# Layer norms rebuilt on a centering matmul, and four stages run without barriers, in a two-layer hybrid model kernel

## The diff under test

A norm now centers by one matmul with (identity minus mean), squares on ScalarE out of PSUM, takes the variance by one matmul with the mean matrix, so that every partition has it, and forms the factor as exp(-0.5 ln(var + eps)) on ScalarE over 128x512; VectorE multiplies the centered values in PSUM by it. The barriers from narrow attention's end to the experts are gone (8 become 4). Between wide and narrow attention, batch 3 of the first ffn and of norm 2 moves into narrow attention's first pass; norm 3 of batches 0 to 2 runs ahead of the last batch's output projection, and the second ffn takes batch 3 after the others. The gelu MLP takes its batches in pairs, and norm 8 of batches 0 and 1 starts inside it. The first pass uses two pairs of PSUM banks for its first 16 units instead of three pairs in rotation. In the last expert chunk norm 9 copies some centered values and variances out of PSUM. Constant rows of narrow attention are loaded earlier.

```diff
-        def ln_mean(pe, i, c, src):
-            nc.tensor.matmul(ln_banks(i, c)[0], k("mean"), ch(src, c), start=True, stop=True).then_inc(sem("ln_mean"), 1)
+        def ln_center(pe, i, c, src):
+            nc.tensor.matmul(ln_banks(i, c)[0], k("center"), ch(src, c), start=True, stop=True) \
+                .then_inc(sem("ln_cent"), 1)
 
         def ln_var(pe, i, c):
             pe.wait_ge(sem("ln_sq"), ln_at(i, c))
-            for j in range(TPC):
-                last = nc.tensor.matmul(ln_banks(i, c)[1][:, j:j + 1], ln_squares(i, c)[:, j * P:(j + 1) * P],
-                                        k("mean")[:, 0:1], start=True, stop=True)
-            last.then_inc(sem("ln_var"), 1)
-
-        def ln_spread(pe, i, c):
...
+            nc.tensor.matmul(ln_banks(i, c)[1], k("mean"), ln_factor(i, c), start=True, stop=True) \
+                .then_inc(sem("ln_var"), 1)
...
-            nc.scalar.activation(ln_squares(i, c), ch(dst, c), ACT.Square).then_inc(sem("ln_sq"), 1)
+            nc.scalar.activation(ln_factor(i, c), ln_banks(i, c)[0], ACT.Square).then_inc(sem("ln_sq"), 1)
+
+        def ln_log(act, i, c, kept=False):
+            act.wait_ge(sem("ln_var"), ln_at(i, c))
+            nc.scalar.activation(ln_factor(i, c), ln_factor(i, c) if kept else ln_banks(i, c)[1], ACT.Ln, bias=v("eps")) \
+                .then_inc(sem("ln_log"), 1)
 
         def ln_root(act, i, c):
-            act.wait_ge(sem("ln_var"), ln_at(i, c))
-            nc.scalar.activation(dev[:, TPC * c:TPC * (c + 1)], ln_banks(i, c)[1][:, 0:TPC], ACT.Sqrt, bias=v("eps")) \
-                .then_inc(sem("ln_std"), 1)
...
+            act.wait_ge(sem("ln_log"), ln_at(i, c))
+            nc.scalar.activation(ln_factor(i, c), ln_factor(i, c), ACT.Exp, scale=-0.5).then_inc(sem("ln_rec"), 1)
+
+        def ln_roots(act, *chunks):
+            for i, c in chunks:
+                ln_log(act, i, c)
+            for i, c in chunks:
                 ln_root(act, i, c)
...
+            dve.wait_ge(sem("ln_rec"), ln_at(i, c))
+            last = nc.vector.tensor_tensor(ch(dst, c), ch(dst, c) if held else ln_banks(i, c)[0], ln_factor(i, c), ALU.mult)
...
                 for n in range(2 * PAIRS):
                     pass1(n)
...
+                    else:
+                        if n == 0:
+                            mix_rk(pe, 0, 3)
+                        if n == 2:
+                            mix_v(pe, 0, 3)
+                        if n == 5:
+                            pe.wait_ge(sem("x_done"), x_at("mix0", 3))
+                            ln_center(pe, self.ln, 3, x)
+                        if n == 7:
+                            ln_var(pe, self.ln, 3)
+                        if n >= 1:
+                            self.proj_pe(pe, [jobs[self.first + n - 1]])
...
+                if meanwhile:
+                    meanwhile(pe)
                 for half in range(2):
                     project(self.ng // 2 - 1, half)
...
+        def early_norm_pe(pe):
+            pe.wait_ge(att_b.s("exp"), att_b.units)
+            pe.wait_ge(att_b.s("oset"), att_b.ng // 2)
+            for c in range(3):
+                pe.wait_ge(att_b.s("add"), c + 1)
+                ln_center(pe, 3, c, acc_narrow)
+            for c in range(3):
+                ln_var(pe, 3, c)
...
+        def mix_pe(pe):
+            for c in range(3):
+                pe.wait_ge(sem("x_done"), x_at("norm", c))
+                ln_center(pe, 4, c, x)
+            pe.wait_ge(att_b.s("add"), B)
+            ln_center(pe, 3, 3, acc_narrow)
+            for c in range(3):
+                ln_var(pe, 4, c)
+            ln_var(pe, 3, 3)
+            for c in range(3):
+                mix_rk(pe, 1, c)
+            pe.wait_ge(sem("x_done"), x_at("norm", 3))
+            ln_center(pe, 4, 3, x)
+            for c in range(3):
+                mix_v(pe, 1, c)
+            ln_var(pe, 4, 3)
+            mix_rk(pe, 1, 3)
+            mix_v(pe, 1, 3)
...
             for n in range(B * FB):
...
+                fc1(n)
                 if n >= 2:
                     fc2(n - 2)
+                if n == 12:
+                    for c in range(2):
+                        pe.wait_ge(sem("x_done"), x_at("linear", c))
+                        ln_center(pe, 8, c, x)
...
             a_pe(pe)
-            att_b.pe(pe)
+            att_b.pe(pe, early_norm_pe)
+            mix_pe(pe)
+            lin_pe(pe)
+            moe_pe(pe, 0, 8)
             stage_end(pe, 2)
-            ln_pe(pe, 3, acc_narrow)
...
```

More of the change, by code:

```diff
@@ L277, in ln_act @@
[L277 to L289, removed]
@@ new lines, in ln_root, with ln_act @@
+        def ln_root(act, i, c):
+            act.wait_ge(sem("ln_log"), ln_at(i, c))
[4 more added lines that the diff above has]
+            for i, c in chunks:
+                ln_root(act, i, c)
+        def ln_act(act, i):
+            for c in range(B):
+                ln_square(act, i, c)
+            ln_roots(act, *((i, c) for c in range(B)))
@@ L297, in ln_scale, with ln_dve, x_at @@
             last.then_inc(sem("ln_out"), 1)
[L299 to L303, removed]
+        def ln_dve(dve, i, dst, g=None, b=None):
             for c in range(B):
                 ln_scale(dve, i, c, dst, g, b)
+        def x_at(stage, c):
+            return B * ("mix0", "norm", "mix1", "linear", "experts").index(stage) + c + 1
         def conv_dve(dve, dst, src, c, center, left, right, bias):
@@ L868, in a_sp @@
                 if g >= 1:
-                    invert(g - 1)
+                    gather(g - 1)
+                    spread(g - 1)
                 if g + 1 < NGA:
                     shift(g + 1)
-            invert(NGA - 1)
+            sp.wait_ge(sem("a_t"), UNITS * NGA)
+            for m in range(2):
+                att_b.rows(sp, m)
+            gather(NGA - 1)
+            for m in range(2, 4):
+                att_b.rows(sp, m)
+            spread(NGA - 1)
             sp.wait_ge(sem("a_invgot"), 32 * NGA)
@@ L949, in jobs @@
                             for j, (kind, k) in enumerate(which)]
-                return [(kind, k, j if j < first else 6 + (j - first) % 2, which[j - 2] if j >= first + 2 else None)
+                return [(kind, k, (0, 3, 1, 4, 2)[j] if j < first else 6 + (j - first) % 2, which[j - 2] if j >= first + 2 else None)
                         for j, (kind, k) in enumerate(which)]
@@ L1100, in sp @@
                 if not self.masked:
-                    sp.wait_ge(sem("a_t"), UNITS * NGA)
-                    for m in range(4):
-                        self.rows(sp, m)
                     sp.wait_ge(self.s("rows"), self.at("rows", 256))
@@ L1309, in dve @@
                 if self.masked:
-                    ln_center(dve, self.ln, 3, x, xn)
-                self.proj_dve(dve, jobs[self.first:early])
-                if not self.masked:
+                    self.proj_dve(dve, jobs[self.first:early])
+                else:
                     self.scale_dve(dve)
@@ L1315, in dve @@
                     row_max(n)
-                    if self.masked and n == 3:
-                        ln_recip(dve, self.ln, 3)
-                    if self.masked and n == 6:
-                        ln_scale(dve, self.ln, 3, xn)
-                        self.mask_dve(dve, 3, B)
                     if n == PAIRS:
                         turn(0)
-                    if n >= PAIRS:
-                        self.proj_dve(dve, [jobs[early + n - PAIRS]])
+                    if self.masked:
+                        if n == 5:
+                            ln_scale(dve, self.ln, 3, xn)
+                            self.mask_dve(dve, 3, B)
+                        if n >= PAIRS:
+                            self.proj_dve(dve, [jobs[early + n - PAIRS]])
+                    else:
+                        if n >= 1:
+                            self.proj_dve(dve, [jobs[self.first + n - 1]])
+                        if n == 3:
+                            mix_add(dve, 0, 3)
+                        if n == 9:
+                            ln_scale(dve, self.ln, 3, xn)
                 for g in range(self.ng):
@@ L1447, in mix_gate, with mix_act @@
             nc.scalar.activation(pbuf[:, 4 + c, :], pbuf[:, 4 + c, :], ACT.Square).then_inc(sem("mix_sq"), 1)
-        def mix_act(act, r, i):
-            ln_act(act, i, xn)
-            for c in range(B):
-                mix_gate(act, r, c)
+        def mix_act(act):
+            for c in range(3):
+                ln_square(act, 3, c)
+            ln_roots(act, (3, 0), (3, 1), (3, 2))
+            for c in range(3):
+                ln_square(act, 4, c)
+            ln_square(act, 3, 3)
+            ln_roots(act, (4, 0), (4, 1), (4, 2), (3, 3))
+            for c in range(3):
+                mix_gate(act, 1, c)
+            ln_square(act, 4, 3)
+            ln_roots(act, (4, 3))
+            mix_gate(act, 1, 3)
         def mix_rates(dve):
@@ L1470, in mix_add, with mix_dve @@
```

(121 more changed lines are left out.)

307 lines of the change are left out of this document (125 added, 182 removed).

## The program it belongs to

```python
x = x + wide_attention(_layernorm(x))       # 16 heads of 64, 4 key groups
x = x + ffn(_layernorm(x))                  # token shift, sigmoid gate, squared relu
x = x + diff_attention(_layernorm(x))       # 16 heads of 8, two softmaxes, ends in its own norm
x = x + ffn(_layernorm(x))                  # the same weights as above
x = x + linear_attention(_layernorm(x))     # has two norms of its own, ends in a gelu MLP of 512
x = x + experts(_layernorm(x))              # 8 experts of 512, all of them on every token
x = x + masked_attention(_layernorm(x))     # 16 heads of 8
x = x + experts(_layernorm(x))

def _layernorm(x, axis=-1, eps=1e-05):
    m = jnp.mean(x, axis=axis, keepdims=True)
    v = jnp.var(x, axis=axis, keepdims=True)
    return (x - m) / jnp.sqrt(v + eps)
```

## Baseline

| what | before |
|---|---|
| median of 3 runs | 1993.78 us (1983.61 to 1995.31) |
| profiled execution: own time, span | 1993.74 us, 1991.3 us |
| TensorE busy | 1782.9 us (90%) |
| VectorE busy | 1300.3 us (65%) |
| ScalarE busy | 974.7 us (49%) |
| GpSimd busy | 752.7 us (38%) |
| mean granted TensorE clock | 0.93 of full |

### One profiled run, no edit

The page is one execution under the profiler, slowest core; times in us unless marked ns, Lnnn a source line. Parts: engine busy times, 40 slices in busy tenths (PEclk is TensorE's granted clock), DMA queues, the critical chain, the costliest instruction groups (busy, mean ns, idle before and its releaser), DMA issues. The chain is left out here.

```text
span 1991.3 us, 30898 instructions
## 1 busy us (share of the span) xinstructions
PE 1782.9 (90%) x11403; PEld 756.9 (38%) x11514; DVE 1300.3 (65%) x1718; ACT 974.7 (49%) x1388; POOL 752.7 (38%) x885
## 2 busy tenths in 40 slices
PE   6999999998779899998786879999989997799998
PEld 3343434433422222222554444444432222444443
DVE  5677766772578888994469535555568883456554
ACT  4465666554347777777124222333326775233332
POOL 1577777777030111110005005555431111255554
PEclk9899999999879999999678779999988998799999
DMA  5010110000223321110000001111113210010111
GB/s 223 2 24 24 24 24 14 23 24 25 92 83 121 103 59 51 57 59 28 6 1 0 0 15 35 32 32 35 48 59 102 70 56 23 28 32 32 35 33 32
DMA packets 74511, 87.78 MB, mean 44 GB/s; under 512 B 27432, under 2 KB 50352, under 8 KB 74128
## 3 DMA queue, kind: packets, MB, share of 16 engines
q1 hardware_dynamic: 74384, 86.06, 14.0%
HBM read 64.27 MB, written 21.11 MB: 43 GB/s over the span
## 5 line engine op out<-in xcount | busy, mean ns | idle before, releaser
L1286 DVE TENSOR_REDUCE mx_n<-ps 128x2 f32<-128x1024 f32 x384 | 453.7, 1213 | 46.6 <-PE ps L1171 44.0
L1889 POOL TENSOR_TENSOR arena<-pbuf 128x512 bf16<-128x512 f32 x256 | 290.5, 1136 | 272.8 <-DVE pbuf L1833 272.7
L1771 ACT ACTIVATE pbuf<-ps 128x512 f32<-128x512 f32 x256 | 153.0, 598 | 383.4 <-PE ps L1714 373.4
L831 POOL TENSOR_TENSOR arena<-pbuf 128x512 bf16<-128x512 f32 x256 | 266.7, 1055 | 137.3 <-ACT pbuf L618 137.3
L1833 DVE TENSOR_TENSOR pbuf<-pbuf,ps 128x512 f32<-128x512 f32 x256 | 175.3, 685 | 209.5 <-PE ps L1714 161.4
L1273 ACT ACTIVATE pbuf<-ps 128x1024 f32<-128x1024 f32 x258 | 263.2, 1026 | 77.6 <-PE ps L1183 67.6
L1714 PE MATMUL ps<-arena,moe 128*128 128x512 bf16 (+1 forms) x753 | 286.1, 380 | 1.1
L667 DVE TENSOR_REDUCE mx<-ps 128x1 f32<-128x512 f32 x256 | 174.1, 686 | 115.0 <-PE ps L434 113.2
L618 ACT ACTIVATE pbuf<-ps 128x512 f32<-128x512 f32 x256 | 151.9, 597 | 182.7 <-PE ps L494 181.4
L1199 PE MATMUL ps<-pbuf,arena 128*32 128x256 f32 x2064 | 168.0, 399 | 4.3 <-ACT sq L1254 4.1
L1171 PE MATMUL ps<-arena 50*128 50x512 bf16 x768 | 155.2, 402 | 14.8 <-DVE mx_n L1286 11.0
(11 more groups left out here) (250 smaller groups left out, 2854.8 us busy)
## 6 DMA issues: line engine op xcount, KB each, us to landing
arena<-e_w SPq DMA_DIRECT2D x64, 256.0 KB, 3.1
arena<-n_q SPq DMA_DIRECT2D x96, 96.0 KB
arena<-n_k SPq DMA_DIRECT2D x96, 96.0 KB
std<-a_rec SPq DMA_DIRECT2D x32, 256.0 KB, 3.9
moe<-moe_w SPq DMA_DIRECT2D x1, 6144.0 KB, 23.7
std<-n_rec SPq DMA_DIRECT2D x24, 256.0 KB
n_q<-arena SPq DMA_DIRECT2D x8, 384.0 KB, 2.9
n_k<-arena SPq DMA_DIRECT2D x8, 384.0 KB, 3.1
```

The costliest lines, as they stand in the source:

```text
L831: nc.gpsimd.tensor_tensor(p_low[n % P_SLOTS], p_all[n % P_SLOTS], parts(p_all[n % P_SLOTS])[:, :, 1], ALU.subtract).then_inc(sem("a_rest"), 1)
L1286: nc.vector.reduce_max(mx_n[:, g % 2, at:at + 2], self.slot("d", n), AX.X).then_inc(self.s("max"), 1)
L1889: nc.gpsimd.tensor_tensor(hid_rest[n % 4], hid[n % 4], parts(hid[n % 4])[:, :, 1], ALU.subtract) \
```

## On the chip

The kernel now needs 1.3% less time.

The changed kernel takes 1966.37 us (median of 4 runs, 1961.12 to 1971.30) against 1994.55 us (4 runs, 1983.61 to 1996.34): ratio 0.9866, 95% interval 0.9828 to 0.9905. The profiled execution took 1967.34 us, with a span of 1965.4 us where the kernel before has 1991.3.

A forecast was written before the change was run, and what follows sets the result against it. The prediction took chains between engines, not one engine's work, as the bound. Opening 8, tail 10, expert norm 4 and other norms 4 were summed to 26 to 28 us, giving 1967 us, range 1948 to 1984.

The forecast's parts named there:

- the tail of narrow attention: Tail of narrow attention: three of four batches of the norm fit into TensorE's 9.46 us wait before the last projection; 10 us kept.
- The opening: Start of narrow attention: last batch's mixing and norm held back, first pass near 545 us instead of 561.4; 8 us kept.
- The norms' new form: Other norms: fewer small steps, but a logarithm and exponential on ScalarE; half a microsecond gained each for eight, 4 us.
- The table loads: ScalarE in the new norms: a table load of 1.28 us that may come twice.
- its other side: Every norm: ScalarE's functions and table loads add 3 us to each of eleven, 2010 us; slower by over 1% had chance 0.05.
- The expert norm's early start: Expert norm: starts for two batches under the last hidden layer, gaining 4 us.
- Barriers cost little: Removed barriers: the barriers themselves cost little; no separate term in the sum.
- The third attention's norm: Norm of the third attention: fits into the idle time of an expert chunk, priced at zero.
- the 28 beside it: Whole kernel: upper end of the predicted total gain, given as 26 to 28 us.

## Looking back

### Why the prediction held in the total, and where its steps missed

The forecast was 1967 us and faster; measured were 1966.37 us. The total came out, not all of the terms did.

**Main cause: a norm moved into a wait.** Most of the gain, 16.1 of 25.9 us of span, is at the tail of narrow attention. The sums of the softmax go through device memory before the last output projection; TensorE waited 9.46 us there and then did a whole norm, and a second one behind a barrier. With three of four batches of that norm run inside the wait, the stretch from the last projection to norm 5 fell from 58.8 to 42.7 us. Putting this one thing back raised it to 55.5, so 12.8 of the 16.1 us are the early norm; the kernel then took 1979.96 us, where on the same chip a kernel that still had the early norm, and only the last batch's mixing and norm of the opening moved back, took 1968.16. The prediction named this mechanism and kept 10 us for the stretch, 6.1 less than came: 2.8 are the early norm itself, 2.7 the norms' new form there (58.8 to 56.1 us with the form alone, which the prediction priced apart) and 0.6 the rest. More was gained than the wait of 9.46 us. With the norm put back, the three batches' centering and variance took 7.1 us behind the projection, and TensorE then waited 5.25 us for ScalarE's and VectorE's part, 12.4 together. TensorE also ran quicker inside the wait: three centerings took 2.81 us there and 4.53 behind it.

**The opening: right in size, wrong in reason.** The prediction put the gain down to holding the last batch's mixing and norm back, from some 16 us, of which 8 would stay. The first pass did start near the forecast 545 us, at 541.8, and 6.1 us stayed. But with mixing and norm of the last batch put back ahead of the first pass, the pass started at 551.4 and the opening grew by only 0.7 us. With the eight projections that had also stood ahead of it put back too, it started at 561.5, and the opening was 99.9 us, against 100.0 before the change and 93.9 after. So the late start had two causes, of which the prediction read one, and the one that it left out is the one that pays: the projections run between the first-pass units, where TensorE would wait on VectorE's row maxima, and putting them back on top cost 5.3 of the 6.0 us. The mixing could have stood in a wait of 9.43 us for the first operands from memory.

**The norms' new form: priced at a gain of 4, nothing to be measured.** The prediction gave half a microsecond for each of eight norms. The form alone in the kernel before took 1991.77 us, ratio 1.0011 (0.9991 to 1.0031). In that run the six norms from the end of narrow attention to the experts did get shorter, by 1.1 to 3.0 us each and 14.7 in all (18.0 to 15.0 us at the second norm of linear attention), but their stages kept only 5.1. What the step left out is what TensorE does meanwhile. The old norm gave it small matmuls up to its end (variance and spreading, 32 of each in the trace's count for four batches); the new one leaves it idle for 4.1 to 5.4 us behind the last two norms of linear attention and the experts' norm, while ScalarE forms the factor and VectorE scales. After that wait the granted clock is 0.50, the lower of its two levels (1.2 GHz), and the next matmuls take 2.08 us a pair where they took 1.02, the first router 6.98 us where it took 4.29. Filling the wait with unused matmuls brought the clock there to 1.00, the pair to 1.12 us and the router to 3.72. The kernel then took 1955.44 us (1954.38 to 1956.40), ratio 0.9825 (0.9786 to 0.9864) to the kernel before; on the same chip a kernel without them, alike but for the place of one batch's mixing and norm, took 1965.19 to 1970.27. The Trainium skill, "TensorE: Matmul & The Clock Gate", section "What's actually happening", has it that the throttled state is the default and activity releases it; the trace agrees, with 0.50 behind an idle stretch and 1.00 behind a filled one.

**The table loads came twice, as feared, without binding every norm.** The prediction held it possible that the table load of 1.28 us comes twice in each norm, and its other side was that ScalarE's functions bind every norm, for 2010 us. There are 14 loads ahead of logarithms and 14 ahead of exponentials for the eleven norms, 1283 ns each, where the root had 11, and ScalarE is the busiest engine around the norm at narrow attention's end and the next (18.7 of 27.1 us). Still, with the form alone the six norms from there to the experts got shorter, so this did not turn the result. The norm ahead of the first ffn, over three batches, did not: from its first centering to the first mixing matmul it took 14.3 us instead of 11.1, of which some 2.5 are VectorE waiting for and doing the last scaling of wide attention. The Trainium skill, "ScalarE: Activation LUTs", section "Table sets: the hidden batching unit", counts one load for a logarithm and then an exponential, since one set holds both; here the compiled program loads before each, and the measurement decides.

**The expert norm's early start: 4 forecast.** From the MLP's first matmul to the router's it is 42.0 us instead of 43.2, and the router gives back 2.7. The kernel before with the norms' new form alone, without the early start, also takes 42.0, so no run shows a gain of the early start. The experts' norm of all four batches still goes through one row of logarithms and one of exponentials behind the last batch's squares, so two early batches bring little.

**Barriers cost little: open.** With two of the four removed barriers put back, behind the second ffn and behind linear attention, the two places became 4.5 us longer in the trace; the time rose to ratio 0.9933 (0.9907 to 0.9958) from 0.9866 (0.9828 to 0.9905), which is more than these places explain. The prediction put the barriers at next to nothing in its sum; 4.5 us is not nothing, and why the time rose by more stays open.

**The third attention's norm: priced at zero, not settled.** Masked attention took 225.9 us after the change and 219.7 before. The two kernels with the old norm there took 217.3 and 219.7 us, the six with the new one from 219.3 to 225.9; no run changed this norm alone, so whether it costs something is open.

**The sum.** The terms 8, 10, 4 and 4 make 26; the 28 beside it has no term. The traces size 12.8 us for the early norm, 6.0 for the opening's order and 5.1 for the form in the stages that hold norms 3 to 8, 24 of the 25.9 us by which the spans differ; the two barriers' 4.5 would come on top, and overlap with these. The form's 5.1 rest on the stages of one trace, as the run with the form alone shows no gain in its time. So the total came out partly by luck: the tail was set too low by 6.1, the expert norm's 4 show in no run, and wide attention was 3.2 us shorter and the part from the experts on 4.6 longer without a price on either. The time itself is known only to a ratio of 0.9828 to 0.9905, a gain of 19 to 34 us, so a hit to within a microsecond says little.

### What to carry to other kernels

Look for a wait that ends on a transfer's round trip, and ask which later work is ready for the other batches: moving it in can win more than the wait's own length (12.8 us for a wait of 9.46 here), as what other engines do for that work leaves the path too. When a norm or a like chain moves from TensorE to ScalarE, count not only the chain but the matmuls behind it, at the clock that an idle TensorE leaves (0.50 of full here); work that fills the wait, even useless work, paid here. And a saving in an opening should be credited by undoing its parts one by one, as the visible reordering need not be the one that pays.

### What was unexpected of the hardware

Extra matmuls made the kernel faster: unused ones that took 26.0 us in all, and the span fell from 1965.4 to 1953.3 us, as the mean granted clock rose from 0.937 to 0.946; some 6 of these 12 us lie where the matmuls were put. The runs also lay closer together, 2.0 us apart against 4.2 to 10.2 in three kernels without them, four runs each. And code that did not change moved by several microseconds between kernels: the passes of narrow attention, the same loop in all eight kernels, took from 357.4 to 364.4 us, and masked attention, the same code in six of them, from 219.3 to 225.9, so a difference of 5 us in one of these stages of one trace is no finding by itself.
